# Weight preparation spread over four slots of each expert, in a routed gated block on one core

### What is the reference?

```python
# x (4,1024,1024), ctx (4,1024,256), wg (1024,8), W (8,1024,1024) [expert, out, in], b (8,1024)
def xattn(c, adj):                       # c: ctx, adj: layernorm(x)
    si = einsum('bnd,d->bn', c, Wm[0, :256]);  sj = einsum('bnd,d->bn', c, Wm[0, 256:])
    return 0.6 * sigmoid(si[:, :, None] + sj[:, None, :] + bm[0]) + 0.4 * adj

def ffn(x):
    xt = x.reshape(-1, 1024)
    probs = softmax(xt @ wg)
    idx = argmax(probs, axis=-1)
    gate = take_along_axis(probs, idx[:, None], axis=1)
    expert_out = einsum('nh,eoh->neo', xt, W) + b[None]
    return einsum('ne,neo->no', one_hot(idx, 8) * gate, expert_out).reshape(4, 1024, 1024)

x = x + tanh(g_xattn) * xattn(ctx, layernorm(x))
x = x + tanh(g_ffn) * ffn(layernorm(x))
```

### What was edited?

Every expert gets at least four slots, and each of its first four slots prepares two pieces (a granule) of the next expert's weights; a slot has one of four kinds of work instead of five. One granule is loaded at a time, by four larger DMAs, straight after the blocks of the next tile, and the bias is loaded in four parts. ScalarE cuts the pieces before it computes the exponents' sum. The first expert's pieces 0 to 6 are prepared during tiles 20 to 28 of the first stage. The largest possible number of slots becomes 66 instead of 42. The scatter index is computed by an operation with a scalar operand from SBUF instead of a second tensor. The slot loops of SyncE, GpSimd, ScalarE and VectorE, not TensorE's, begin at the head of an instruction fetch block.

```diff
+    FIRST_PIECE = 20
-    SLOTS = -(-((N + E * (P - 1)) // P + 1) // TURN) * TURN
+    GRAN = 4
+    PG = K // GRAN
+    SLOTS = -(-(max(GRAN * (E - 1) + N // P, N // P + E) + 1) // TURN) * TURN
     TAB = SLOTS + TURN
-        w_raw = sb("w_raw", [P, WR, NB, QW])
+        w_raw = sb("w_raw", [P, PG, NB, QW])
...
+        def piece_at(t):
+            m = (t - FIRST_PIECE) * 3 // 4
+            fresh = t >= FIRST_PIECE and m < K - 1 and (t - 1 < FIRST_PIECE or (t - 1 - FIRST_PIECE) * 3 // 4 != m)
+            return m if fresh else None
+        def slot_loop(engine):
+            return nc.Fori(0, SLOTS // TURN, engines=[engine.engine], head_slot={engine.engine: 0})
...
# SyncE, in a slot
+            def load_granule(row0):
+                for q in (0, 2, 1, 3):
+                    sp.dma_start(w_raw[32 * q:32 * (q + 1), :, :, :].rearrange("p m b c -> p (m b) c"),
+                                 in_blocks(W_rows[row0, :], q, PG * NB)).then_inc(w_landed, 16)
                         load_blocks(sp, row_of(t + 3), r + 3)
+                        with sp.If(work > 1):
+                            settled(w_hi_ready, K * e + K + PG * j + 1)
+                            sp.dma_start(bias_bc[...], bias[...]).then_inc(bias_landed, 16)
+                            with sp.If(work > 2):
+                                settled(w_turned, K * e + K + PG * j + PG)
+                                load_granule(bass.ds(o, P * PG))
...
                         load_rows(sp, row_of(t + 2), r + 2)
-                        with sp.If(work > 2): ...    # four pieces, then in another branch four more and the bias
...
# ScalarE, in a slot
                         xt_high(t + 2, (r + 2) % RING, cut_a)
-                        exp_sum(t + 1, (r + 1) % RING)
-                        with act.If(work > 2):
-                            last_pieces()
...
-                            with act.If(odd < 1):
-                                first_pieces()
+                        with act.If(work > 1):
...
+                            for n in range(PG):
+                                cut_high(e + 1, j, n, par, (cut_b, cut_a)[n % 2])
+                        exp_sum(t + 1, (r + 1) % RING)
...
# VectorE, in the first stage
+                if (m := piece_at(t)) is not None:
+                    first_piece(m)
...
-                nc.vector.tensor_tensor(scatter_row[:, s:s + 1], rows[:, s, TOK:TOK + 1].bitcast(I32),
-                                        beyond[:, bass.ds(t, 1)], ALU.max)
+                nc.vector.tensor_scalar(scatter_row[:, s:s + 1], rows[:, s, TOK:TOK + 1].bitcast(I32),
+                                        beyond[:, bass.ds(t, 1)], None, ALU.max)
...
-            link(nc.vector.tensor_scalar(n_slots[:, :], n_slots_i[:, :], 1.0, None, ALU.max))
+            link(nc.vector.tensor_scalar(n_slots[:, :], n_slots_i[:, :], float(GRAN), None, ALU.max))
...
# VectorE, in a slot
-                    with dve.If(work > 1): ...       # four pieces in one or both of two nested branches
+                    with dve.If(work > 0):
                         dve.wait_ge(xt_ready, t + 2)
                         turn_rows(t + 2, TURN // 2 * i + (r + 2) // 2, r % 2, cut_a)
+                        with dve.If(work > 1):
...
+                            turn_weights(e + 1, j, 0, cut_b)
+                            xt_low(t + 2, home, cut_a)
+                            dve.wait_ge(xt_ready, t + 3)
+                            turn_weights(e + 1, j, 1, cut_a)
+                            cut_low(e + 1, j, 0, par, cut_b)
+                            cut_low(e + 1, j, 1, par, cut_a)
+                            settled(w_ready, K * e + K + PG * j + PG)
+                        with dve.Else():
+                            xt_low(t + 2, home, cut_a)
                         finish(t, r)
```

More of the change, by code:

```diff
@@ L50, in build @@
     NOBODY = 2 * N
-    WR = 4
     x_t = x.rearrange("b (p c) h -> b c p h", c=TB)
@@ L108, in build @@
         total = sb("total", [P, E])
[L109 to L112, removed]
         row = sb("row", [P, TAB])
         row_f = sb("row_f", [P, TAB])
-        not_last = sb("not_last", [P, TAB])
-        used = sb("used", [P, TAB])
-        kinds = sb("kinds", [P, TAB])
         limit = sb("limit", [P, TAB])
-        slot_tab = sb("slot_tab", [P, 4, TAB], I32)
+        slot_tab = sb("slot_tab", [P, 5, TAB], I32)
         in_place = sb("in_place", [P, RING], I32)
         n_filled = sb("n_filled", [P, 1], I32)
-        beyond = sb("beyond", [P, TAB], I32)
+        beyond = sb("beyond", [P, TAB])
         scal = sb("scal", [P, RING, 8])
@@ L142, in build, with by_slot @@
         lower_f, ones = th[:, RTH - 1, 0:P], th[:, RTH - 2, 0:P]
-        after_start, start_by_slot = [ctx_tr[:, :, :, :].rearrange("p c d n -> p (c d n)")[:, TAB * E * j:TAB * E * (j + 1)]
-                                      .rearrange("p (s e) -> p s e", e=E) for j in range(2)]
-        end_by_slot = sj[:, 0, :, :].rearrange("p n c -> p (n c)")[:, 0:TAB * E].rearrange("p (s e) -> p s e", e=E)
+        def by_slot(tile):
+            return tile[:, 0:TAB * E].rearrange("p (s e) -> p s e", e=E)
+        after_start = by_slot(ctx_tr[:, :, :, :].rearrange("p c d n -> p (c d n)"))
+        end_by_slot, start_by_slot = [by_slot(sj[:, j, :, :].rearrange("p n c -> p (n c)")) for j in range(2)]
+        spare = [sj[:, j, :, :].rearrange("p n c -> p (n c)")[:, TAB * E:] for j in range(2)]
+        n_begun, newest, nth, base, not_last = [spare[0][:, TAB * j:TAB * (j + 1)] for j in range(5)]
+        used, kinds, granule, with_load = [spare[1][:, TAB * j:TAB * (j + 1)] for j in range(4)]
         wt = sb("wt", [P, 2, 2, K, H], F32R)
@@ L172, in build @@
         row_stored = [sem(f"row_stored{s}") for s in range(RX)]
-        w_landed = [sem(f"w_landed{s}") for s in range(WR)]
+        w_landed = sem("w_landed")
         xb_landed = [sem(f"xb_landed{s}") for s in range(2)]
@@ L275, in _, with settled @@
         def _(sp):
+            def settled(done, value):
+                sp.wait_ge(done, value)
+                sp.sem_inc(sp_passed, 1)
             for g in range(2):
@@ L293, in _, with load_first @@
             sp.dma_start(bias_bc[:, 0, :], bias[0:1, :].to_broadcast([P, H])).then_inc(bias_landed, 16)
[L295 removed]
+            W_rows = W.rearrange("e o h -> (e o) h")
+            def load_granule(row0):
                 for q in (0, 2, 1, 3):
[L297 to L299 removed]
+                    sp.dma_start(w_raw[32 * q:32 * (q + 1), :, :, :].rearrange("p m b c -> p (m b) c"),
+                                 in_blocks(W_rows[row0, :], q, PG * NB)).then_inc(w_landed, 16)
+            def load_first(g):
+                if g:
+                    sp.wait_ge(w_turned, PG * g)
+                load_granule(slice(P * PG * g, P * PG * (g + 1)))
+            load_first(0)
             for g in range(4, NG):
@@ L306, in _ @@
                 sp.dma_start(xr[:, slot_of(t), 0:H], tile_of(x_t, t)).then_inc(x_landed[slot_of(t)], 16)
[L307 to L311, removed]
+            for g in range(1, GRAN + 1):
+                load_first(g)
             for s in range(RX):
@@ L324, in _ @@
             load_blocks(sp, row_of(2), 2)
[L325 to L329, removed]
+            with slot_loop(sp) as i:
                 for r in range(TURN):
                     t = TURN * i + r
-                    work = sp.value_load(slot_tab[0:1, 0, bass.ds(t, 1)], min_val=0, max_val=4)
+                    work = sp.value_load(slot_tab[0:1, 0, bass.ds(t, 1)], min_val=0, max_val=3)
@@ L333, in _ @@
                     with sp.If(work > 0):
-                        sp.wait_ge(xb_turned, t + 2)
+                        settled(xb_turned, t + 2)
                         load_blocks(sp, row_of(t + 3), r + 3)
[L336 to L353, removed]
+                        with sp.If(work > 1):
+                            e = sp.value_load(slot_tab[0:1, 1, bass.ds(t, 1)], min_val=0, max_val=E - 2)
+                            j = sp.value_load(slot_tab[0:1, 3, bass.ds(t, 1)], min_val=0, max_val=GRAN - 1)
+                            settled(w_hi_ready, K * e + K + PG * j + 1)
+                            sp.dma_start(bias_bc[:, bass.ds((e + 1) % 2, 1), bass.ds(j * (P * PG), P * PG)]
+                                         .rearrange("p a h -> p (a h)"),
+                                         bias[bass.ds(e + 1, 1), bass.ds(j * (P * PG), P * PG)].to_broadcast([P, P * PG])
+                                         ).then_inc(bias_landed, 16)
+                            with sp.If(work > 2):
+                                o = sp.value_load(slot_tab[0:1, 4, bass.ds(t, 1)], min_val=0, max_val=E * H - P * PG)
+                                settled(w_turned, K * e + K + PG * j + PG)
+                                load_granule(bass.ds(o, P * PG))
@@ L358, in _ @@
                             sp.nop()
[L359 to L369, removed]
+                        if r == 0:
```

(134 more changed lines are left out.)

37 lines of the change are left out of this document (11 added, 26 removed).

### Where does the old version spend its time?

The page is one execution under the profiler, slowest core; times in us unless marked ns, Lnnn a source line. Parts: engine busy times, 40 slices in busy tenths (PEclk is TensorE's granted clock), DMA queues, the critical chain, the costliest instruction groups (busy, mean ns, idle before and its releaser), DMA issues.

```text
span 683.4 us, 14019 instructions
## 1 busy us (share of the span) xinstructions
PE 566.5 (83%) x2841; PEld 452.3 (66%) x2842; DVE 446.5 (65%) x557; ACT 274.0 (40%) x408; POOL 333.6 (49%) x489
## 2 busy tenths in 40 slices
PE   7798888978409969969869996995999899699990
PEld 5566666766308858858748885884887687488870
DVE  3386877896799866846783786676388447843420
ACT  2485677766324333323432333333333233323220
POOL 1476877789403354326336334433642364256540
PEclk8799999999858989989989998998999999989995
DMA  7912676593888775865776587577576647446440
GB/s 251 413 46 96 210 231 241 193 289 141 271 283 227 220 224 184 226 189 168 227 221 184 169 230 220 186 206 221 186 197 205 190 157 186 156 138 207 157 127 13
DMA packets 83667, 134.72 MB, mean 197 GB/s; under 512 B 11569, under 2 KB 64305, under 8 KB 83505
## 3 DMA queue, kind: packets, MB, share of 16 engines
q1 hardware_dynamic: 73712, 99.47, 49.5%
q0 software_dynamic: 9792, 33.82, 12.9%
HBM read 99.44 MB, written 35.91 MB: 198 GB/s over the span
## 4 chain that ended last, share of the span: by engine, by line
PE 24%; DVE 22%; issue 19%; ACT 8%; DMA 7%; POOL 7%; DVEq 3%; SPq 3%; POOLq 2%; ACTq 2%
PE pair L1058 10%; DVE wt L782 8%; ACT wt L598 4%; DVE xr L718 4%; PE pair L985 4%; PE pair L996 3%; DVE pair L777 3%; PE pair L969 3%; DMA out_x<-rows,scatter_row 3%; DVE rows L804 2%; PE pair L974 2%; DMA rows<-table 2%; ACT rb L617 2%; DVE xc_tr L725 1%; POOL scal L476 1%
## 5 line engine op out<-in xcount | busy, mean ns | idle before, releaser
L1058 PE MATMUL pair<-wt,xt 128*128 x1728 | 415.8, 404 | 66.7 <-DVE rows L804 45.8
L1058 PEld LDWEIGHTS pair<-wt,xt 128*128 128x128 f32 x1728 | 335.9, 195 | 146.3 <-issue 71.0
L488 POOL TENSOR_TENSOR rows<-rows,rb 128x1024 f32<-128x1024 f32 x37 | 88.7, 2397 | 164.5 <-ACT rb L617 162.9
L782 DVE TENSOR_TENSOR wt<-pair,wt 128x1024 f32 (+1 forms) x64 | 77.6, 1212 | 31.4 <-ACT wt L598 31.4
L598 ACT ACTIVATE wt<-pair 128x1024 f32 (+1 forms) x64 | 64.2, 1024 | 78.0 <-DVE pair L777 70.3
L604 ACT ACTIVATE xt<-pair 128x1024 fp32r<-128x1024 f32 x38 | 39.0, 1026 | 136.7 <-DVE pair L790 136.4
L777 DVE STREAM_TRANSPOSE pair<-w_raw 128x1024 f32<-128x1024 f32 x64 | 79.8, 1252 | 2.3 <-issue 0.2
L790 DVE STREAM_TRANSPOSE pair<-xb 128x1024 f32<-128x1024 f32 x38 | 47.7, 1255 | 46.8 <-issue 27.3
L804 DVE SCALAR_TENSOR_TENSOR rows<-pair,scal,rows 128x1024 f32<-128x1024 f32 x36 | 46.0, 1279 | 42.9 <-PE pair L1058 42.1
L794 DVE TENSOR_TENSOR xt<-pair,xt 128x1024 fp32r<-128x1024 f32 x38 | 46.4, 1221 | 30.9 <-ACT xt L604 30.9
L617 ACT ACTIVATE rb<-bias_bc,scal 128x1024 f32 (+1 forms) x37 | 46.0, 1244 | 48.4 <-POOL scal L485 41.1
(11 more groups left out here) (123 smaller groups left out, 412.0 us busy)
## 6 DMA issues: line engine op xcount, KB each, us to landing
w_raw<-in_L_ffn_W SPq DMA_DIRECT2D x256, 128.0 KB, 2.9
xb<-table SPq DMA_DIRECT2D x156, 128.0 KB, 2.6
rows<-table SPq DMA_DIRECT2D x38, 520.0 KB, 3.6
xr<-in_x SPq DMA_DIRECT2D x32, 512.0 KB, 7.3
ctx_in<-in_ctx SPq DMA_DIRECT2D x8, 512.0 KB, 5.4
bias_bc<-in_L_ffn_b SPq DMA_DIRECT2D x8, 512.0 KB, 5.7
out_x<-rows,scatter_row POOLq DMA_INDIRECT x36, 4.2
table<-xr,pos POOLq DMA_INDIRECT x32, 4.5
```

The source lines that it names most:

```text
L488: nc.gpsimd.tensor_tensor(rows[:, k, 0:H], rows[:, k, 0:H], rb[:, :], ALU.add).then_inc(base_ready, 1)
L782: nc.vector.tensor_tensor(where[:, :, 1].rearrange("p a k o -> p (a k) o"), ps[:, :].rearrange("p (k o) -> p k o", k=K), where[:, :, 0].re ...
L1058: last = nc.tensor.matmul(out_ps[r % 2][:, HALF * h:HALF * (h + 1)], xt[:, r % RING, x_part, k, :], wt[:, bass.ds(par, 1), w_part, k, HALF ...
```

### What were the times without the change?

| what | value |
|---|---|
| time, median of 3 (lowest to highest) | 685.04 us (684.12 to 697.04) |
| the profiled execution: its own time, its span | 685.01 us, 683.4 us |
| granted TensorE clock, mean | 0.925 of full |
| busy share TensorE / VectorE / ScalarE / GpSimd | 83% / 65% / 40% / 49% |
| matmuls of the slots (L1058) | 1,728, 415.8 us busy |
| turning weights (L777) and cutting their low part (L782), both VectorE | 64 each, mean 1,252 and 1,212 ns |
| high part of the weights (L598, ScalarE) | 64, mean 1,024 ns |
| adding the scaled bias to the rows (L488, GpSimd) | 37, mean 2,397 ns |
| instruction queues | 163 packets, 1.43 MB |

### What was expected?

The prediction took VectorE's weight pieces and finishing line to hold TensorE in the slots. It summed 685 - 52 (slots) + 5 (first stage) + 32 (empty slots) = 670 us, range 643 to 703.

### What happened to the run time?

The edit cost 3.5% of the run time.

| | before | after |
|---|---|---|
| time, median of 10 runs each | 683.75 us (678.35 to 697.04) | 706.31 us (702.18 to 711.08) |
| profiled execution: its time, its span | 685.01, 683.4 us | 709.98, 708.3 us |
| first tile's transposes start, last tile's start | 33.2, 173.3 us | 33.5, 206.0 us |
| from there to the first matmul of the slots | 30.3 us | 29.9 us |
| first to last matmul of the slots | 461.3 us | 426.2 us |

The ratio is 1.0348, 95% interval 1.0302 to 1.0393: slower. By stretches of the two profiled executions the difference of 24.9 us is +32.4 in the first stage, -0.4 between the stages, -35.1 in the slots and +27.7 at the end (and 0.3 before the first tile).

What follows compares the result with a forecast made beforehand.

Steps and rivals of the forecast that it cites:

- -52 in the slots: Slot loop: evening out VectorE's weight pieces gives 11.4 us a slot plus 10 us for turns, so 472 becomes 420 us.
- +5 in the first stage: Routing stage's last twelve tiles: seven moved pieces add 17 us of VectorE, partly in idle time, partly regained; net plus 5.
- +32 at the end: After the last store: 24 more empty slots passed at an estimated 1.3 us each, plus 32 us.
- The gain in the slots: Slot loop: the forecast saving of 52 us, from 472 to 420 us.
- the 10 us for the loop's turns: Slot loop: allowance left for five turns, after smaller aligned bodies lose most of VectorE's 2.41 and 2.23 us instruction waits.
- 10.46 us for a slot that nothing holds: Slot loop: TensorE's time for one unheld slot, against 13.1 us a slot before; base for the expected 11.4 us.
- The mechanism in the slots: Slot loop: VectorE's four-piece slots hold TensorE; two pieces in each of four slots and smaller aligned bodies relieve this.
- The term for the empty slots: Kernel's end: 30 empty slots passed instead of 6, 1.3 us for each of the 24 more, plus 32 us.
- TensorE's long body: Slot loop's empty slots: TensorE's body, not being aligned, was given as reason for 1.3 us per empty slot.
- The way to the slower side: Empty slots at 2.45 us on any engine, plus 59, and loop gain only 45: 704 us; slower by over 2%, 0.15.

### Why was the prediction wrong?

The prediction was 670 us, faster, as -52 in the slots, +5 in the first stage and +32 at the end. The kernel took 706 us. The main cause: the change lengthens both ends of the kernel, by 32 us in the first stage (26 to 29 of them through the seven weight pieces put into it) and 28 us after the last matmul (empty slots), and its real gain of 35 us in the slots does not pay for that. With both ends taken back (the first expert's pieces between the stages, loops over 42 slots) the kernel took 656.1 us, 0.952 of the kernel before.

- **The step that failed: "17 us more of VectorE there, partly in its idle time, partly regained at the stage's end: plus 5", for seven pieces of the first expert's weights moved into the first stage.** It was +32, and 29 of them lie from tile 20 on, where the pieces stand. VectorE had only 8.3 us of idle time there, less than half of the 17. Nor was that time free: VectorE waits for TensorE's transposes of the same tile, and TensorE waits for VectorE's rows of the next, so a piece in that ring lengthens the ring. From tile 20 on VectorE was busy 47.88 us instead of 34.74, waited 7.4 us for weight loads, a wait that was not there before, and 15.9 us for TensorE instead of 7.6. TensorE waited 22.8 us for VectorE's rows instead of 6.7; it was busy 67% of that stretch instead of 84%, was granted a mean clock of 0.79 instead of 1.00, and its 310 matmuls took 48.3 us instead of 36.2.
- **The runs give the pieces' price.** From tile 20's last transposes to the last tile's, four executions with the pieces in the stage took 68.9 to 71.4 us, three without them (one of the kernel before) 42.3 to 42.4: the pieces cost 26 to 29 us. In the profiled executions 3.4 us of the +32 came before any piece, in a part that differs by up to 7 us between executions. With room for a second granule the loads were no longer waited for; the stretch took 62.8 us and the kernel 695.7, so the loads were 6 to 9 us of the price. With the pieces back between the stages the kernel took 687.8 us, although a load in that version held up the first rows by 6 us. How much of the other 20 us is the clock and how much VectorE's own work was not separated by a run.
- **Nothing was regained between the stages.** From the last transposes to the slots' first matmul 30.3 us passed before and 29.9 after, with seven pieces fewer to prepare there; with all eight back there, and the load behind the first rows, it was 31.6. The chain through that gap has the store of the last rows to the table (7.19 us before the change) and their load back (2.62); that the pieces had been filling the wait for these is read from the chain and agrees with the three numbers.
- **The gain in the slots was too large by 17 us.** Some ten of these were a misreading: 664.9 us, which the line gives as the last start, is the last matmul itself, so the slots had taken 461 us and not 472. The rest is the pace: 426 us instead of 420, or 11.84 us a slot instead of 11.67 with the 10 us for the loop's turns. The sum's 10.46 us for a slot that nothing holds are 45 of its 48 matmuls, as the timeline that was read begins at 655 us; one slot that stands alone took 11.30 us:

```profile
579.10 11.30 PE L1058 MATMUL pair<-wt,xt 128*128 x48 [0.73 <-DVE rows L804]
```

- **The mechanism in the slots held.** TensorE's wait for VectorE's finishing line fell from 45.8 to 7.1 us, and the time for which VectorE waited for nothing that the profile shows, ahead of a slot's rows, from 27.3 to 2.8 us. TensorE's idle time in the slots was 45.8 us in all, so 52 were not to be had from its waits alone: of the 35 gained, 26.5 are idle time and 8.7 shorter matmuls (granted clock 0.97 to 0.98 between 300 and 600 us, 0.93 to 0.96 before). VectorE now waits 65.1 us in 24 slots for a granule to land, a wait that the sum did not have; TensorE waits 12.2 us in three places for the low part of the weights, which VectorE makes behind it.
- **The term for the empty slots was about right, the engine was not, so its size is partly luck.** It was +27.7 us against +32 (24 times the estimated 1.3 us is 31); with all loops over 42 slots the ending, from the last matmul on, fell from 46.2 to 17.0 us and the kernel took 673.6 us. I had put it on TensorE's long body; with TensorE's loop alone cut the ending stayed at 46.6 us. With SyncE's loop alone cut it fell to 37.5. SyncE is last by some 9 us, the other 20 belong to 24 more empty slots on the others: VectorE needed about 0.96 us for each of its 30 (from 664.1, where its last line ends, to 692.8).
- **The way to the slower side** that the prediction named (empty slots at 2.45 us each, 704 us) gives nearly the measured time for the wrong reason. That price was SyncE's before the change (six empty slots from 666.2 to 681.0 us); with the smaller bodies SyncE needed 1.57 us for each of the 24 more, and the rest of the loss came from the first stage.

### What carries over to other kernels?

Idle time of an engine inside a ring of waits is not room for more work: look at what ends the idle time, and if it is an engine that waits for this one in turn, the added work is paid in full and the other engine's clock may fall besides (13 us of added work on VectorE lengthened its stretch by 29 us here). Work that fills a wait for something else costs little where it stands, so moving it away gains little (0.4 us here). A larger bound on a loop whose length is known only at run time is paid on every engine, at 0.8 us (GpSimd, from its last store to 690.6 us) to 1.6 us (SyncE) for each skipped slot here, so price the bound like any other term and look at every engine's own exit from the loop.

### What did the runs show of the hardware?

The larger of the two instruction queues moved 151 packets before and 71 after, when four loop bodies were smaller and began at a block's head. In the ending after the change, behind the last matmul, it still moved 24 packets, and 24 with TensorE's loop cut to 42 slots. With SyncE's loop cut it moved 5 in the last 37 us, although four engines passed 30 empty slots each. So in the ending it was SyncE's loop that kept loading its instructions, although it begins at a block's head, and TensorE's, which has the most instructions in a slot (96 matmuls and weight loads), did not.

```profile
q14 instruction: 24, 0.20, 1.4%
```

```profile
q14 instruction: 5, 0.04, 0.3%
```

These are the rows of the instruction queue (packets, MB, share) from 664 us to the end, after the change and with SyncE's loop cut. The Trainium skill, in "Runtime: NRT & Kernel Launch", section "Instruction fetch mechanics", says that a taken branch to a place outside the loaded pages has to wait for a fetch, and that TensorE's instruction memory is four times that of most engines (128 KiB against 32). The packets agree with both; no run here measured a body's size.

TensorE's clock dropped in a stage where it was still busy two thirds of the time: a mean of 0.79 of full, so part of the 72 us at 1.2 GHz, in a stretch that had been at 2.4 GHz throughout. From 131 to 147 us the granted clock was still 1.00; then TensorE waited 4.10 us for VectorE, and it was 0.65 from 147 to 151 us and 0.50 from 151 to 155. The eight transposes of a tile took 1.09 us before that wait and 1.97 behind it:

```profile
143.10 1.09 PE L931 MATMUL pair<-ident,xr 128*128 128x128 f32 x8 [0.64 <-DVE xr L699]
...
150.25 1.97 PE L931 MATMUL pair<-ident,xr 128*128 128x128 f32 x8 [4.10 <-DVE xr L699]
```
